# Routing the expert tokens in two phases around the last graph sums

## The edit

Blocks 0 to 6 (FIRST = 7) are ranked while the last two blocks are being summed. From them come six full units (K1 = 6, R1 = 3 rounds), whose rows are gathered at once. The sums of the last two blocks are split by the two parts of beta and interleaved, with the first ranks and slots between their parts. The last block's turn, router and join are put between the matmuls of the first round. All remaining tokens are ranked, placed and gathered under rounds 0 to 2, and the gates are computed there as well. Three groups of `warm` matmuls between the routing steps (5, 7 and 18) are gone, and those of 9 and 2 become 6 and 4. The rows of the first three rounds, the bias rows and some tables lie in other places of SBUF, and the edge-list fallback follows suit.

```diff
-PAIRED = NT - 4
+FIRST = NT - 3
+PAIRED = NT - 2
+R1 = ((FIRST * P - NEXP * (U - 1)) // U) // 2
+K1 = 2 * R1
 GATE_SCALE = 8192.0
-AHEAD = 4
+AHEAD = R1 + 3
...
+                pool.wait_ge(s("rows_stored"), 16 * FIRST)
+                pool.wait_ge(s("nodes_ready"), 1)
+                for j in range(R1):
                     gather_rows(j)
-                pool.wait_ge(s("exp_rows"), 2)
+                pool.wait_ge(s("last_rows"), 16 * (NT - FIRST))
+                pool.wait_ge(s("nodes_ready"), 2)
+                for j in range(R1, AHEAD):
+                    gather_rows(j)
+                pool.wait_ge(s("exp_rows"), 4)
...
-                act.wait_ge(s("rows_stored"), 16 * NT)
+                act.wait_ge(s("rows_stored"), 16 * FIRST)
                 act.wait_ge(s("w1_loaded"), 16 * NEXP)
                 act.wait_ge(s("experts_ready"), 1)
                 own = w1_copy(0)
+                if fast:
+                    second_norm(NT - 2, "last_rows")
                 xs_evac(0)
+                if fast:
+                    parts_copy(NT - 2)
+                    second_norm(NT - 1, "last_rows")
+                    parts_copy(NT - 1)
...
+            def first_units():
+
+                dve.wait_ge(s("ranked"), FIRST)
+                fulls = ch.mark(V.tensor_scalar(full_i[:, :], bankC[:, 0:NEXP], U / 2 - 0.5, 1.0 / U, ALU.subtract, ALU.mult))
...
+                sh = [P, FIRST, 2, R1]
+                ch.link(V.tensor_tensor(tile_hot[:, 0:FIRST, :, 0:R1], unit_halves[:, :, 0:R1].unsqueeze(1).broadcast_to(sh),
+                                        unit_f[:, 0:FIRST].unsqueeze(2).unsqueeze(3).broadcast_to(sh), ALU.is_equal))
+                V.tensor_tensor(sent_node[:, 0:FIRST, :, 0:R1], tile_hot[:, 0:FIRST, :, 0:R1],
+                                pay[:, 0:FIRST, 0].unsqueeze(2).unsqueeze(3).broadcast_to(sh),
+                                ALU.mult).then_inc(s("sent_ready"), 1)
+                experts_of(0, K1, firsts[:, 1, :])
...
+            def first_nodes():
+
+                dve.wait_ge(s("at_slots"), 1)
+                nodes(bankC, 0, R1)
...
+                h_evac(0)
+                dve.wait_ge(s("experts_ready"), 1)
+                half_w1(1)
+                xs_norm(2)
+                choose(PAIRED, 2)
+                add_hot(PAIRED)
+                V.tensor_tensor(shifted[:, :, :], logit[:, :, :], over_exp(top[:, :]), ALU.subtract).then_inc(s("shift_ready"), 1)
+                dve.wait_ge(s("last_rows"), 16 * (NT - FIRST))
+                dve.wait_ge(s("w2_loaded"), 16 * NEXP)
+                w2_copy(0)
+                h_evac(1)
+
+                dve.wait_ge(s("ranked"), FIRST + 1)
+                tiled = ch.mark(V.tensor_scalar(tiles_i[:, :], bankA[2][:, 0:NEXP], U / 2 - 0.5, 1.0 / U, ALU.add, ALU.mult))
...
+                V.tensor_tensor(sent_node[:, :, :, R1:], tile_hot[:, :, :, R1:],
+                                pay[:, :, 0].unsqueeze(2).unsqueeze(3).broadcast_to(sh), ALU.mult).then_inc(s("sent_ready"), 1)
...
+                nodes(bankA[3], R1, R)
...
+                w2_copy(1)
...
+                h_evac(2)
+                xs_norm(3)
...
+                w2_copy(2)
+                xs_norm(4)
+                for j in range(R1 - 1):
+                    add_b2(j)
+                    result(j)
...
+                choose(NT - 4, 1)
+                add_hot(NT - 4)
+                first_units()
+                two_counts(NT - 2)
+                first_nodes()
+                graph_out(NT - 2)
+                second_norm(NT - 2, c, first_left)
+                graph_out(NT - 1)
+                second_norm(NT - 1, c, lambda: xs_norm(0))
+                choose(NT - 3, 1)
+                add_hot(NT - 3)
...
+            def last_ranks():
+
+                pe.wait_ge(s("routed"), read_by(PAIRED) + 1)
+                for i in range(FIRST, NT):
+                    rank(i)
+                totals(bankA[2], NT - 1).then_inc(s("ranked"), 1)
...
+            def first_slots():
+
+                pe.wait_ge(s("lanes_ready"), 2)
+                pe.wait_ge(s("sent_ready"), 1)
+                to_slots(lambda i, h: sent_node[:, i, h, 0:R1], FIRST, bankC, 2 * P, R1).then_inc(s("at_slots"), 1)
...
+            def last_slots():
+
+                pe.wait_ge(s("lanes_ready"), 3)
+                pe.wait_ge(s("sent_ready"), 2)
+                to_slots(lambda i, h: sent_node[:, i, h, R1:], NT, bankA[3], 2 * P + R1, R - R1).then_inc(s("at_slots"), 1)
...
-                warm(bankA[0], 5)
...
-                warm(bankA[0], 7)
...
-                warm(bankA[1], 18)
...
+                    for c in range(KC):
+                        last = both(bankB, xT_of[par], e * (KC * H), w1_sb, w1s, c, c + 1)
+                        if c == KC - 1:
+                            last.then_inc(s("h_done"), 1)
+                        if inside and c in inside:
+                            inside[c]()
...
+                    warm(bankB, 6)
+                    second_turn(NT - 2)
+                    pe.wait_ge(s("xT2_ready"), NT - 1)
+                    warm(bankB, 4)
                 pe.wait_ge(s("experts_ready"), 1)
-                xs_turn(0)
+                xs_turn(0, first=True)
+                if fast:
+                    router(NT - 2)
+                    join(NT - 2)
                 pe.wait_ge(s("w1_loaded"), 16 * NEXP)
-                up(0, None)
-                pe.wait_ge(s("sent_ready"), 2)
-                to_slots(1, bankR, 0, NPAY - 1).then_inc(s("at_slots"), 1)
+                pe.wait_ge(s("xs_out"), 1)
+                up(0, 0, {1: last_turn, 2: last_router, 3: last_join} if fast else None)
+                pe.wait_ge(s("xT2_ready"), NT)
                 xs_turn(1)
                 h_turn(0)
                 xs_turn(2)
-                up(1, 1)
+                up(1, 1, {2: last_ranks})
                 pe.wait_ge(s("w2_loaded"), 16 * NEXP)
                 down(0, 0)
+                last_slots()
                 h_turn(1)
+                up(2, 0)
+                pe.wait_ge(s("experts_ready"), 2)
                 xs_turn(3)
-                with pe.Fori(1, R // 2 - 1) as m:
+                down(1, 1)
+                gate_slots()
+                h_turn(2)
+                xs_turn(4)
+                up(3, 1)
+                down(2, 0)
+                h_turn(3)
+                xs_turn(5)
+                with pe.Fori(2, R // 2 - 1) as m:
...
+                def last_sums():
+
+                    a, b = NT - 2, NT - 1
+                    pe.wait_ge(s("x1_ready"), a - 1)
+                    pe.wait_ge(s("dve_route"), 1)
+                    rank(a - 3).then_inc(s("ranked"), 1)
+                    two_counts(a)
+                    pe.wait_ge(s("lhs_ready"), a + 2)
+                    for d in range(NT):
+                        partial(d, 0, range(1))
+                        if d == 1:
+                            join(a - 2)
+                        if d == HB + 1:
+                            second_turn(a - 1)
+                    pe.wait_ge(s("x1_ready"), b - 1)
+                    pe.wait_ge(s("lhs_ready"), b + 2)
+                    for d in range(NT):
+                        last = partial(d, 1, range(1))
+                        if d == 3:
+                            router(a - 1)
+                    last.then_inc(s("sums_half"), 1)
+                    first_ranks()
+                    for d in range(NT):
+                        last = partial(d, 0, range(1, 2))
+                        if d == 3:
+                            join(a - 1)
+                    last.then_inc(s("sums_done"), 1)
+                    first_slots()
+                    for d in range(NT):
+                        last = partial(d, 1, range(1, 2))
+                    last.then_inc(s("sums_done"), 1)
                 pe.wait_ge(s("b1_ready"), 1)
-                for i in range(NT):
+                for i in range(NT - 2):
                     sums(i)
-                rank(PAIRED).then_inc(s("ranked"), 1)
-                rank(PAIRED + 1).then_inc(s("ranked"), 1)
-                join(NT - 2)
-                pe.wait_ge(s("x1_ready"), NT - 1)
-                warm(bankA[0], 9)
-                second_turn(NT - 1)
-                warm(bankA[0], 2)
```

More of the change, by code:

```diff
@@ L178, in build @@
         mid = sb("mid", [P, NT * NS // 2 + 2 * KC * H], f32)
-        rows = mid[:, 0:R * ROW].rearrange("p (j c) -> p j c", j=R)
+        rows = mid[:, 0:(R - R1) * ROW].rearrange("p (j c) -> p j c", j=R - R1)
         wide_iota = mid[:, 0:T_WIDE]
@@ L272, in build @@
         tiles_i = sb("tiles_i", [P, NEXP], i32)
-        before = sb("before", [P, NEXP, NEXP], f32)
+        before = sb("before", [P, 2, NEXP, NEXP], f32)
         tiles_to = sb("tiles_to", [P, NEXP], f32)
@@ L328, in chosen_by, with row_of @@
         def chosen_by(i):
-            return i + 1 if i < PAIRED else PAIRED + (i - PAIRED) // 2 + 1
+            return min(i, PAIRED) + 1
         def read_by(i):
```

(147 more changed lines are left out.)

230 lines of the change are left out of this document (159 added, 71 removed).

## The computation

```python
n = layernorm(x)
sums = segment_sum((n @ wn)[dst], src, 1250)
x = x + n @ wc + sums / counts[:, None] + bias
n = layernorm(x)
probs = softmax(n @ Wr + br)            # 8 experts
G, idx = max(probs), argmax(probs)
h1 = relu(einsum('nh,ehf->nef', n, W1) + b1)
eo = einsum('nef,efh->neh', h1, W2) + b2
x = x + G[:, None] * eo[arange(1250), idx]
```

## Where the time went without the edit

| | |
|---|---|
| median of 3 runs | 338.23 us (337.38 to 339.67) |
| the profiled execution | 338.23 us |
| its span | 336.3 us |
| PE busy, share of the span | 318.7 us (95%) |
| DVE busy | 218.0 us (65%) |
| ACT busy | 195.7 us (58%) |
| POOL busy | 69.8 us (21%) |

### Its profile

One profiled execution on the slowest core, in us unless ns is written; L12 is line 12 of the kernel. 1 busy time (PEld: TensorE's weight loads), 2 busy tenths in 40 slices (PEclk: granted clock), 3 DMA queues, 4 the chain that ended last, 5 costly groups with the idle time before them and its releaser, 6 DMA issues.

```text
span 336.3 us, 7385 instructions
## 1 busy us (share of the span) xinstructions
PE 318.7 (95%) x2029; PEld 177.1 (53%) x2030; DVE 218.0 (65%) x794; ACT 195.7 (58%) x545; POOL 69.8 (21%) x67
## 2 busy tenths in 40 slices
PE   8999999999999999999999985889999999999991
PEld 3557567576576666767777732243333344333330
DVE  4999999999999972446566666264444444445440
ACT  3979879879789778444454242065444444555520
POOL 1120000000000005800000004773333333334322
PEclk9999999999999999999999999599999999999998
DMA  7940099300000000780010399663112112111110
GB/s 231 356 112 0 5 364 387 120 0 0 0 0 0 1 2 0 242 323 33 36 61 31 101 362 331 209 182 101 59 60 62 52 51 62 52 63 48 61 53 7
DMA packets 16922, 35.50 MB, mean 106 GB/s; under 512 B 1798, under 2 KB 2602, under 8 KB 16894
## 3 DMA queue, kind: packets, MB, share of 16 engines
q1 hardware_dynamic: 11694, 21.77, 18.3%
q0 software_dynamic: 3616, 10.57, 10.1%
q10 hardware_dynamic: 1584, 2.84, 2.3%
HBM read 29.98 MB, written 6.30 MB: 108 GB/s over the span
## 4 chain that ended last, share of the span: by engine, by line
PE 78%; DVE 6%; issue 3%; DMA 1%; ACT 1%; POOL 0%; POOLq 0%; DVEq 0%
PE bankB L1393 16%; PE bankA L1298 14%; PE bankA L1393 13%; PE bankA L1235 9%; PE bankB L1260 8%; PE bankC L1279 7%; DVE ring L800 2%; PE bankC L1417 2%; PE bankT L1384 2%; DMA mid<-node_rows,node_i 1%; PE bankR L1218 1%; PE bankT L1325 1%; PE bankR L1333 1%; PE bankA L1466 1%; DVE ring L798 1%
## 5 line engine op out<-in xcount | busy, mean ns | idle before, releaser
L800 DVE TENSOR_SCALAR ring<-tabs,lists 128x280 bf16<-128x280 f16 x330 | 80.6, 293 | 1.1
L529 ACT ACTIVATE ring<-tabs,lane_half 128x128 bf16<-128x128 f16 x208 | 65.8, 394 | 0.1
L1298 PE MATMUL bankA<-beta,lhs 128*128 128x512 f32 x200 | 53.0, 405 | 0.0
L1395 PE MATMUL bankA<-xrow,part 128*64 128x512 f32 x112 | 50.4, 592 | 0.0
L1393 PE MATMUL bankA<-w_sb,part 128*64 x112 | 50.4, 593 | 0.0
L669 ACT COPY xrow<-w_sb 128x2048 f32 (+1 forms) x14 | 25.8, 1843 | 36.3 <-PE bankB L1395 29.6
L1235 PE MATMUL bankA<-ring 128*128 128x280 bf16 (+27 forms) x603 | 46.3, 228 | 0.4 <-DVE ring L800 0.3
L660 ACT ACTIVATE part<-bankC,b1T 128x64 f32<-128x64 f32 x112 | 24.7, 329 | 30.5 <-PE bankC L1417 29.6
L1235 PEld LDWEIGHTS bankA<-ring 128*128 128x128 bf16 x603 | 40.2, 97 | 3.7 <-DVE ring L800 1.0
L1298 PEld LDWEIGHTS bankA<-beta,lhs 128*128 128x128 f32 x200 | 35.4, 189 | 6.3 <-issue 0.2
L468 POOL DMA_INDIRECT result<-mid,out_i x14 | 24.4, 1744 | 65.6 <-DVE mid L1020 65.6
(11 more groups left out here) (172 smaller groups left out, 458.4 us busy)
## 6 DMA issues: line engine op xcount, KB each, us to landing
w_sb<-in_L_ffn_W SPq DMA_DIRECT2D x16, 1024.0 KB, 11.0
node_rows<-xrow ACTq DMA_DIRECT2D x10, 257.0 KB, 3.1
xrow<-in_x SPq DMA_DIRECT2D x9, 256.0 KB, 8.4
w_graph<-in_L_gnn_wn SPq DMA_DIRECT2D x4, 256.0 KB, 4.7
w_graph<-in_L_gnn_wc SPq DMA_DIRECT2D x1, 1024.0 KB, 8.1
tabs<-tables POOLq DMA_DIRECT2D x1, 348.0 KB, 6.5
bias_b<-in_L_gnn_bias POOLq DMA_DIRECT2D x1, 256.0 KB, 4.3
mid<-node_rows,node_i POOLq DMA_INDIRECT x14, 4.0
```

The source lines that it names most:

```text
L529: last = nc.scalar.activation(ring[:, r, 0:P], iota16[:, 0:P], ACT.Sign, scale=-1.0, bias=lane_half[:, bass.ds(i * TPC + r, 1)])
L800: last = V.tensor_scalar(ring[:, r, P:OH], iota16[:, :], key[:, bass.ds(i * TPC + r, 1)], 1.0 if r in on_act else 2.0, ALU.is_equal, ALU.mult)
L1298: last = mm(bankA[par][:, :], lhs[:, par, d, :], beta[:, a, d, :], start=d == 0 and a == 0, stop=True, skip_group_check=True)
L1395: last = mm(bank[U:P, :], tokens[:, c * P + U:(c + 1) * P], copied[:, c * H:(c + 1) * H], start=c == 0, stop=c == KC - 1, skip_group_check ...
```

## Expected

A serial chain of dependencies, no full engine, was taken to bound the kernel where the change acts. 10.5 + 2.7 - 1.5 - 6.5 - 1 was put at 4 us gained: 338.2 - 4.2 = 334.0 us, between 328 and 340.

## Timing with the edit

The changed kernel takes 341.78 us (median of 17 runs, 339.81 to 344.21) against 338.23 us before (17 runs, 336.25 to 339.67). Predicted were 334.0 us.

What follows compares the result with a forecast made beforehand.

Steps and rivals of the forecast that it cites:

- The limit before: Between the graph sums' end near 193 and the first expert matmul at 212.09, a serial dependency chain bounds, no engine full.
- The lead at the start: First gather near 199 and first up-projection near 201.5, about 10.5 us sooner, by starting the chain from seven blocks.
- The clock's return: At the first up-projection, full instead of half clock for its eight matmul pairs returns another 2.7 us.
- the last block's work put between its matmuls: The last block's turn, router and join, now inside the first up-projection, take back 1.5 us.
- the second slots: TensorE waits about 1 us for the slots of the second routing, which runs between weight copies on VectorE.
- The payback that was listed: After the early start, TensorE waits of 6.5 us for second slots and rows, plus 1 us for a clock dip.
- the fourth pair's rows: TensorE waits 3.5 us for the rows of the fourth unit.
- the fifth's: TensorE waits 2 us for the rows of the fifth unit, behind the gate chain.
- a dip of the clock: The clock dips in TensorE's waits for slots and rows, costing 1 us.
- The payback that was not: The rest of the rounds, beyond the listed waits, is full in both kernels; no cost was put there.
- The other side: VectorE's backlog delays the first gather 3 us, second routing adds 4 us at half clock: 341 us; slower chance 0.20.

## Review

### Why the prediction was wrong

The main cause of the slower time lies between the third up-projection and the fifth: these two rounds took 26.72 us instead of 16.08, and the 10.6 us lost there are more than the 7.4 us won ahead of them. Two chains hold TensorE there and end nearly together. One is VectorE's order: the norm of the fifth pair's rows stands behind the gate sums and the copy of the second weights, TensorE waits 2.82 us for it, and the up-projection behind it takes 1.6 us longer at a lower clock. The other, which the prediction does not have, is the way of the first results out of the core: they came to stand behind GpSimd's queue. With the second routing, the gathers of the last eleven rounds begin at 223.3 us and, with two gathers of bias rows, keep GpSimd until 241.6; before, all gathers ran from 204.9 to 226.2 and were over when the first result came. The scatter of the first result went out at 241.87 though the result was ready at 238.2, it landed 4.0 us later, and VectorE, which has one output buffer, stood for 7.16 us ahead of the second result, with the copy-out of the fourth up-projection behind it.

In the trace of the change as made, this second chain costs TensorE a wait of only 0.98 us, since the first one hides it. When only the first was taken away, by norming the fifth pair's rows early, TensorE waited 6.12 us for the second, and the kernel took 343.43 us. When, on top of that, one plain DMA of SyncE brought as many rows for the last eight rounds, it took 338.49 us, and with a second output buffer as well 334.59 us, 0.9933 of the kernel before (0.9901 to 0.9965), where the change as made has 1.0108. The last two kernels leave out picking the rows of those eight rounds, so 334.59 us shows what the two chains cost and is not the time of a kernel that does the whole work.

Point by point:

- **The limit before.** The prediction said that a chain of dependencies, not an engine, bounded the kernel between the graph sums and the first expert matmul. That was right: the change moved this matmul from 212.09 to 204.16.
- **The lead at the start.** The first gather was to land near 199, and its rows were there at 199.65. The first up-projection was to start near 201.5, and started at 204.16. The step left out here is VectorE's order at the start: the choice of the eighth block stood behind the norm of the tenth, which itself waited for a square root, and TensorE needed it for a join. With the choice put in that gap, TensorE's wait fell from 1.69 to 0.49 us, the up-projection began at 202.26 and the kernel took 339.53 us (1.0055).
- **The clock's return.** The first up-projection of the kernel before runs its pairs at half clock, and the 2.7 us that this costs were to come back in full, less 1.5 us for the last block's work put between its matmuls. TensorE was busy for only 2.19 of the 5 us before 205, and the first pairs again advanced in 0.84 us, at the 1.2 GHz level (granted clock 0.79 from 205 to 210), in the profiled execution; the first up-projection with the work put into it took 6.3 us against 6.6. So the third up-projection was 7.4 us ahead (222.39 against 229.82), not the 10.5 to 11 of the prediction. (The sum has 10.5 + 2.7 - 1.5 = 11.7 us there; less its 1 us for the second slots, which come ahead of the third up-projection, that is 10.7.)
- **The payback that was listed.** The waits were set at 1 us for the second slots, 3.5 for the fourth pair's rows, 2 for the fifth's and 1 for a dip of the clock. They were 0.43, 2.36, 2.82 and 1.6 us (the fourth up-projection took 5.2 instead of 3.6). In sum 7.2 of 7.5: this was about right.
- **The payback that was not.** "The rest of the rounds is full in both" is the sentence that failed. It rested on a stretch of the kernel before, 20.00 of 20 us busy from 240 to 260, which says nothing of the kernel after. The sum ended with the fifth pair's rows and did not follow the results of the first rounds to GpSimd. The fourth up-projection was still 0.25 us ahead of before (237.61 against 237.86), the fifth 3.2 us behind (249.11 against 245.90), and the end 4.0 us behind.
- **The balance.** In the profiled executions a forecast gain of 4.2 us became a loss of 4.0, so 8.2 us were missed: 3.3 because the third up-projection started late (7.4 us ahead, not 10.7), 0.3 in the listed waits behind it (6.8 for 6.5), and 4.6 in what was put at nothing, of which the 0.98 us of waiting behind the first result is one part.
- **The other side.** The 341 us named for it came close to 341.78, but by luck: it supposed a first gather 3 us late, which did not happen, and idle time at half clock, which did in part.

The two limits hid each other. Besides the early norm alone (343.43 us), moving only the first scatter between the gathers gained nothing, 343.02 us. Doing both did not help either, 344.38 us, since the gathers put off then held the second scatter until 247.68. Only the kernel without the late gathers in the queue, and then with a second output buffer, got the time back. The some fifty VectorE instructions of the second routing are in all of these kernels, so they are not the cause by themselves.

The Trainium skill, in "DMA: Bandwidth & Descriptors", section "Issuing engines are not separate DMA queues", says that issuing on several engines saves only the sequencer's time to start a DMA, usually small next to the DMA itself. Here it was a third of the DMA, one gather of 128 rows every 1.30 us on GpSimd against 3.9 us to its landing, and thirteen in a row held the queue for 18.2 us. Taking eight of them off the queue, with the norm early, was worth 5 us. Whether the same indirect gathers would pay on another engine was not run.

What stays open: the plain DMA was not run without the earlier norm, and the second buffer not without the plain DMA, so their shares one by one are not known. It is open how much of the gain from the choice in the gap is clock. And no kernel that does the whole work was run without the late gathers in the queue: of those measured, the one with the choice in the gap is the fastest after the change, at 339.53 us, still 1.0055 of the kernel before.

### What to carry to other kernels

Work that is started in two parts also ends later for its second part: follow that part through every in-order queue it enters, down to what stands behind it there, here the stores behind the gathers. A chain of waits names one limit at a time; where taking it away moves the wait by one instruction and not the end, look for the second limit beside it and take both away at once. And one output buffer, whose store lands after 3.5 to 4 us here, is enough while results come every 8 us, and too little when a delay makes three of them come together.

### What the runs showed of the hardware

- Indirect DMAs leave GpSimd one after another: in a row, each takes 1.00 us of work with 0.30 us to the next, so one every 1.30 us. After a pause the bar is longer in some cases and not in others: after the change, 1.82 us for a gather after 25.55 us of idle time, 1.09 us for one after 51.76 us, and from 1.00 to 1.85 us for the scatters.
- One and the same program has several times, by its clock: in 17 runs of the changed kernel the mean granted clock went from 0.971 to 0.991 and the time from 344.21 to 339.81 us. After a short wait TensorE goes on at 2.4 or at 1.2 GHz, and not alike in each execution: at the start of the first up-projection a pair advanced in 0.84 us in the profiled execution of the changed kernel, and in 0.43 in that of the kernel with the fifth pair's norm early, which differs only behind it. So a short wait can cost more than its own length, and need not: a wait of 2.82 us was followed by 1.6 us lost at the lower clock and one of 1.43 us (in the kernel with the plain DMA) by 1.5 us, while after one of 2.36 us TensorE went on at full clock (granted 1.00 from 222.39 to 237.61).
